# Two rows of the first layer's v tile per convolution step, turned tiles copied earlier, and a looser wait on GpSimd

### Which function is being tuned?

```python
# layer 0: transposed attention over channels
qkv = einsum('bchw,oc->bohw', group_norm(x), w_qkv)        # 384 -> 1152 channels
qkv = depthwise_conv3x3(qkv, w_dw)
q, k, v = split(qkv, 3); q, k = l2norm(q), l2norm(k)        # 8 heads of 48 channels
attn = einsum('bhcn,bhdn->bhcd', q, k) * temperature
out = sum(a * (topk_softmax(attn, kk) @ v) for kk, a in ...)
x = x + einsum('bchw,oc->bohw', out, w_proj)
# layer 1: gated frequency-domain convolution
t = irfft2(rfft2(blocks_8x8(w_in @ group_norm(x))) * filt)
x1, x2 = split(depthwise_conv3x3(t), 2)
x = x + w_out @ (gelu(x1) * x2)
```

### What was edited?

The lead tile is convolved two rows at a time (256 columns a matmul) in steps 3, 6, 7 and 9 in place of one row in steps 2, 3, 4, 6, 7, 8, 9 and 10; its PSUM area and each copy double. In steps 14 and 17 ScalarE copies the turned piece ahead of the step's products, and in every other step behind them as before. GpSimd's addition waits for the last addition to the same tile, no longer for the one just before it on the engine.

```diff
-            LEAD_AT = [2, 3, 4, 6, 7, 8, 9, 10]
+            LEAD_AT = [3, 6, 7, 9]
+            LEADS = len(LEAD_AT)
...
+            KEPT_FIRST = (14, 17)
...
-            gram_ps, lead_ps = banks[:, 7, 0:PAIRS * HC], banks[:, 7, PAIRS * HC:PAIRS * HC + W]
+            gram_ps, lead_ps = banks[:, 7, 0:PAIRS * HC], banks[:, 7, PAIRS * HC:PAIRS * HC + 2 * W]
...
-                def convolve_lead(b, c, r):
-                    g = b * C + c
-                    if r == 0:
+                def convolve_lead(b, c, n):
+
+                    g, r = b * C + c, 2 * n
+                    if n == 0:
                         pe.wait_ge(u_written, g * STEPS + 2)
 
-                    after(pe, lead_kept, g * R + r)
...
+                    after(pe, lead_kept, g * LEADS + n)
...
-                        last = nc.tensor.matmul(lead_ps, lead_diag[:, i, :], u[:, LEAD, r + tap // 3, tap % 3:tap % 3 + W],
+                        last = nc.tensor.matmul(image(lead_ps), lead_diag[:, i, :],
+                                                u[:, LEAD, r + tap // 3:r + 2 + tap // 3, tap % 3:tap % 3 + W],
                                                 start=(i == 0), stop=(i == len(LEAD_TAPS) - 1))
...
-                    nc.scalar.copy(lead_y[:, r * W:(r + 1) * W], lead_ps).then_inc(lead_kept, 1)
+                    nc.scalar.copy(lead_y[:, 2 * n * W:2 * (n + 1) * W], lead_ps).then_inc(lead_kept, 1)
...
-                        for e, i, back in PRODUCT_AT.get(j, []):
+                        d, i, back = TURN_AT.get(j, (0, 0, 0))
+                        kept = at(b, c, back) if j in TURN_AT else None
+                        if kept and j in KEPT_FIRST:
+                            keep_turned(*kept, d, i)
+                        for e, n, back in PRODUCT_AT.get(j, []):
                             if at(b, c, back):
-                                pool_product(*at(b, c, back), e, i)
+                                pool_product(*at(b, c, back), e, n)
                         if j in LEAD_AT:
                             keep_lead(b, c, LEAD_AT.index(j))
-                        if j in TURN_AT:
-                            d, i, back = TURN_AT[j]
-                            if at(b, c, back):
-                                keep_turned(*at(b, c, back), d, i)
-                                if i == 0:
-                                    square(*at(b, c, back), d)
+                        if kept and j not in KEPT_FIRST:
+                            keep_turned(*kept, d, i)
+                        if kept and i == 0:
+                            square(*kept, d)
...
-                        after(pool, pooled, n)
+                        if i:
+                            pool.wait_ge(pooled, nth_added(b, c, e, i - 1) + 1)
```

More of the change, by code:

```diff
@@ L550, in carry_lead @@
                 def carry_lead(b, c):
-                    sp.wait_ge(lead_ready, (b * C + c + 1) * R)
+                    sp.wait_ge(lead_ready, (b * C + c + 1) * LEADS)
                     sp.wait_ge(products, nth_added(b, c, LEAD, len(LEAD_ADDED) - 1) + 1)
@@ L608, in project @@
                     last.then_inc(up_ready, 1)
-                def convolve_lead(b, c, r):
-                    g = b * C + c
-                    if r == 0:
+                def convolve_lead(b, c, n):
+                    g, r = b * C + c, 2 * n
+                    if n == 0:
                         pe.wait_ge(u_written, g * STEPS + 2)
-                    after(pe, lead_kept, g * R + r)
-                    if first_chunk(b, c) and r == 0:
+                    after(pe, lead_kept, g * LEADS + n)
+                    if first_chunk(b, c) and n == 0:
                         pe.wait_ge(gram_cleared, 1)
-                    if r == 0:
+                    if n == 0:
                         after(pe, gram_added, g - 1)
                     for i, tap in enumerate(LEAD_TAPS):
-                        last = nc.tensor.matmul(lead_ps, lead_diag[:, i, :], u[:, LEAD, r + tap // 3, tap % 3:tap % 3 + W],
+                        last = nc.tensor.matmul(image(lead_ps), lead_diag[:, i, :],
+                                                u[:, LEAD, r + tap // 3:r + 2 + tap // 3, tap % 3:tap % 3 + W],
                                                 start=(i == 0), stop=(i == len(LEAD_TAPS) - 1))
@@ L632, in turn, with multiply_gram @@
                     last.then_inc(turned_ready, 1)
-                def multiply_gram(b, c, p, lead_rows):
+                def multiply_gram(b, c, p, leads):
                     g = b * C + c
@@ L640, in multiply_gram @@
                         pe.wait_ge(gram_cleared, 1)
-                    pe.wait_ge(lead_kept, lead_rows)
+                    pe.wait_ge(lead_kept, leads)
                     for r in range(R):
@@ L663, in chunk @@
                             if at(b, c, back):
-                                multiply_gram(*at(b, c, back), p, (b * C + c) * R + sum(n < j for n in LEAD_AT))
+                                multiply_gram(*at(b, c, back), p, (b * C + c) * LEADS + sum(n < j for n in LEAD_AT))
                         if j in TURN_AT:
@@ L673, in _ @@
                     turn(*end, 3, i)
-                multiply_gram(*end, 1, B * C * R)
+                multiply_gram(*end, 1, B * C * LEADS)
                 for d in (4, 5):
@@ L677, in _ @@
                         turn(*end, d, i)
-                multiply_gram(*end, 2, B * C * R)
-                multiply_gram(*end, 3, B * C * R)
+                multiply_gram(*end, 2, B * C * LEADS)
+                multiply_gram(*end, 3, B * C * LEADS)
             @block.scalar
@@ L771, in keep_turned, with keep_lead @@
                                    ).then_inc(turned_kept, 1)
-                def keep_lead(b, c, r):
+                def keep_lead(b, c, n):
                     g = b * C + c
-                    act.wait_ge(lead_ready, g * R + r + 1)
-                    if r == 0:
+                    act.wait_ge(lead_ready, g * LEADS + n + 1)
+                    if n == 0:
                         after(act, v_stored[0], g * 16)
-                    nc.scalar.copy(lead_y[:, r * W:(r + 1) * W], lead_ps).then_inc(lead_kept, 1)
+                    nc.scalar.copy(lead_y[:, 2 * n * W:2 * (n + 1) * W], lead_ps).then_inc(lead_kept, 1)
                 def chunk(b, c, s):
@@ L842, in convolve @@
                         if i == 0 and e == LEAD:
-                            pool.wait_ge(lead_kept, (g + 1) * R)
+                            pool.wait_ge(lead_kept, (g + 1) * LEADS)
                         elif i == 0:
```

### Where does the old version spend its time?

One profiled execution on the slowest core, in us unless ns is written; L12 is line 12 of the kernel. 1 busy time (PEld: TensorE's weight loads), 2 busy tenths in 40 slices (PEclk: granted clock), 3 DMA queues, 4 the chain that ended last, 5 costly groups with the idle time before them and its releaser, 6 DMA issues. The chain is left out here.

```text
span 3734.7 us, 57781 instructions
## 1 busy us (share of the span) xinstructions
PE 3368.3 (90%) x20584; PEld 2679.9 (72%) x20584; DVE 3274.5 (88%) x3386; ACT 2807.7 (75%) x3929; POOL 2894.4 (78%) x1288
## 2 busy tenths in 40 slices
PE   0599999999999999999999769999999998999996
PEld 0487777777777777777777648887777775777773
DVE  6779999999998999999999966665699999799998
ACT  0179999999998999999999922222788886788884
POOL 1169989999999999898999845655688887788884
PEclk9999999999999999999999879999999999999998
DMA  9712122121214122212211169998133333333332
GB/s 368 281 42 81 66 76 83 67 76 66 74 66 113 66 77 71 77 66 76 83 66 58 39 215 377 386 374 341 70 150 152 152 149 124 129 128 144 138 135 106
DMA packets 207773, 504.66 MB, mean 135 GB/s; under 512 B 13413, under 2 KB 96437, under 8 KB 207157
## 3 DMA queue, kind: packets, MB, share of 16 engines
q1 hardware_dynamic: 183572, 439.23, 32.2%
q10 hardware_dynamic: 16768, 58.83, 3.9%
q0 software_dynamic: 7200, 3.54, 0.5%
HBM read 310.45 MB, written 155.71 MB: 125 GB/s over the span
## 5 line engine op out<-in xcount | busy, mean ns | idle before, releaser
L899 DVE SCALAR_TENSOR_TENSOR banks<-u,taps,banks 128x1024 f32<-128x1024 f32 x1344 | 1647.7, 1284 | 106.6 <-ACT banks L726 100.7
L850 POOL TENSOR_TENSOR pool_y<-pool_y,product 128x1024 f32<-128x1024 f32 x512 | 1225.7, 2394 | 155.1 <-ACT product L726 93.7
L1705 POOL TENSOR_TENSOR p_x<-p_x,f_product 128x1024 f32<-128x1024 f32 (+1 forms) x272 | 616.5, 2267 | 188.1 <-ACT f_product L1619 143.3
L726 ACT ACTIVATE product<-u,taps 128x1024 f32<-128x1024 f32 x640 | 732.0, 1170 | 6.2 <-POOL pool_y L850 6.2
L606 PE MATMUL banks<-x_high,wq_high 128*128 128x512 f32 x1728 | 727.0, 421 | 0.0
L606 PE MATMUL banks<-x_high,wq_low 128*128 128x512 f32 x1728 | 685.0, 396 | 0.0
L606 PE MATMUL banks<-x_low,wq_high 128*128 128x512 f32 x1728 | 684.3, 396 | 0.0
L1759 DVE SCALAR_TENSOR_TENSOR banks<-f_u,taps,banks 128x1024 f32<-128x1024 f32 (+1 forms) x510 | 627.5, 1230 | 14.1 <-ACT banks L1619 4.1
L715 ACT ACTIVATE u<-banks,bias 128x512 f32<-128x512 f32 x576 | 405.7, 704 | 137.5 <-PE banks L606 137.5
L606 PEld LDWEIGHTS banks<-x_low,wq_high 128*128 128x128 f32 x1728 | 326.5, 189 | 79.9
L1233 POOL TENSOR_TENSOR low<-loaded,high 128x1024 fp32r<-128x1024 f32 x96 | 228.7, 2410 | 191.2 <-ACT high L1173 191.2
(11 more groups left out here) (209 smaller groups left out, 6391.5 us busy)
## 6 DMA issues: line engine op xcount, KB each, us to landing
st_x<-in_x SPq DMA_DIRECT2D x32, 1536.0 KB, 11.4
loaded<-v_scratch SPq DMA_DIRECT2D x32, 1536.0 KB, 12.9
p_x<-in_x SPq DMA_DIRECT2D x32, 1536.0 KB, 15.3
x_scratch<-p_x ACTq DMA_DIRECT2D x32, 1536.0 KB, 12.9
loaded<-x_scratch SPq DMA_DIRECT2D x32, 1536.0 KB, 9.7
p_x<-x_scratch SPq DMA_DIRECT2D x30, 1536.0 KB, 6.8
out<-p_x SPq DMA_DIRECT2D x30, 1536.0 KB, 5.6
a_x<-in_x SPq DMA_DIRECT2D x29, 1536.0 KB, 7.3
```

Source lines behind the costliest of these rows:

```text
L726: return nc.scalar.activation(image(to), shifted(t, tap), ACT.Copy, scale=taps[:, t, tap:tap + 1])
L850: nc.gpsimd.tensor_tensor(to, to, product[:, ADDED.index((e, i)) % PRODUCTS], ALU.add).then_inc(pooled, 1)
L899: nc.vector.scalar_tensor_tensor(image(to), shifted(t, tap), taps[:, t, tap:tap + 1], image(acc[d % 2]), ALU.mult, ALU.add).then_inc(done, 1)
L1705: nc.gpsimd.tensor_tensor(to, to, product[:, i % PRODUCTS, 0:height(c) * W], ALU.add).then_inc(pooled, 1)
```

### What were the times without the change?

| | |
|---|---|
| median of three runs | 3726.02 us |
| profiled execution, its own time | 3736.47 us |
| its span | 3734.7 us |
| busy over the span: PE, DVE, ACT, POOL | 90%, 88%, 75%, 78% |
| busy in 900 to 1000 us: PE, DVE, ACT, POOL | 93.5, 97.3, 95.4, 92.3 us of 100 |
| granted clock in 900 to 1000 us | 1.00 |
| same centre tap of two neighbouring chunks starts at | 900.93 and 961.28 us, 60.35 apart |

### What did the forecast say?

No engine bounded the first layer alone; TensorE and ScalarE handed each other the lead. Terms of 1.5, 0.8 and 1.5 us a chunk, not fully additive, were taken as 1.2 us times 32 chunks, 38 us: 3688 us, range 3655 to 3722.

### Faster or slower?

New time over old: 0.9826, so faster.

The kernel takes 3664.55 us after the change (3659.96 to 3667.19), beside 3726.32 us before in the same comparison: a ratio of 0.9826, 95% interval 0.9804 to 0.9847. That is 61.8 us, or 61.8 / 32 = 1.93 us a chunk. The forecast was 3688 us with a range of 3655 to 3722.

What follows compares the result with a forecast made beforehand.

Steps and rivals of the forecast that it cites:

- removed hand-overs of v rows: First layer, TensorE waiting for v row copies: eight hand-overs a chunk become four, removing most of 24.6 us, 1.5 us a chunk.
- Two rows in one pass cost 2.2 us instead of 2.4: TensorE's v row matmuls: one two-row pass replaces two single-row passes, an estimate that saves 0.8 us a chunk on TensorE.
- Copying the turned tile before the product: ScalarE's turned copies: frees TensorE's next turn one product earlier; most of 19.3 us goes, but where TensorE has slack.
- GpSimd's additions save 1.5 us a chunk: GpSimd: ten additions a chunk no longer chain, spacing 2.36 instead of 2.51 us; GpSimd, full to about 58 us, stops being next.
- Steps 6 to 10 now carry six rows instead of five: Steps where ScalarE already waits for TensorE: not all savings add up, so 1.2 us a chunk was taken.
- the possible 2.9 us a chunk: Most a chunk of about 60 us could save, given VectorE's floor of 57.5 us.
- The strongest way to the other side: Two-row blocks in steps 6, 7, 9 delay projections; VectorE's centre waits grow 0.6 us a chunk, 3745 us; slower 0.07.

### Why was the prediction right, and what its sum had too small?

The main cause: single v rows in steps 2, 3 and 4 made TensorE wait in steps 3, 4 and 5 until ScalarE had finished the step before (0.36 us, 0.86 us and 1.26 us in one chunk; 2.12 us in all without the 0.36 us that stand before a gram product anyway), so TensorE entered its heavy steps 6 to 12 with nothing in hand. There ScalarE waited for every projection, wrote the centre taps late, and VectorE, which has the most work, stood idle. After the change, with two rows at a time in steps 3, 6, 7 and 9, TensorE starts the gram product of step 5 2.94 us ahead of ScalarE's eviction of that step in place of 0.30 us behind it, steps 5 to 13 take 26.20 us in place of 28.49 us, and VectorE's idle time before its taps falls from 106.6 to 49.6 us. With the two-row steps alone of the change the kernel took 3670.24 us against 3728.2 us, 58.0 us of the whole change's 61.8 us, and the median chunk 58.19 us in place of 60.35 us.

Each step of the prediction in short, and what became of it:

- The kernel gets faster, by removed hand-overs of v rows: right, and the largest term, as forecast. TensorE's wait for v copies ahead of v rows fell from 24.6 to 3.9 us in 960 us. The term of 1.5 us a chunk came from these 24.6 us alone and left out the gram product of step 5, which waited another 13.1 us for v copies (0.8 us a chunk); that wait is gone too. What counts is which copy TensorE waits for, and not how many there are: with the same four two-row passes but the first in step 4, the kernel took 3752.47 us against 3729.43 us before, slower, as TensorE stopped 1.98 us in step 3 and 1.12 us more than its usual 0.36 us in step 5; with the passes in steps 2, 3, 6 and 7, where no copy holds the gram product of step 5, it took 3679.37 us.

- Two rows in one pass cost 2.2 us instead of 2.4, which saves 0.8 us a chunk on TensorE: 2.16 us against 2.44 us, 1.1 us a chunk, a little more than estimated. But saved work is not saved time: with the same steps and matmuls of one row each the kernel took 3676.91 us, only 6.7 us (0.2 us a chunk) more than with two-row matmuls.

- Copying the turned tile before the product removes a wait where TensorE has slack: right. Alone it gave 3729.50 us against 3728.2 us, nothing, though the 19.3 us of waits for turned copies in 960 us went.

- GpSimd's additions save 1.5 us a chunk and it stops being next in line: the spacing is nearly right (2.38 us where tiles alternate, 2.36 us said), but alone it gave 3724.46 us against 3728.2 us, a ratio of 0.9991 (0.9982 to 1.0001), since GpSimd then waits 60.0 us for products in place of 37.8 us. GpSimd was not next in line, except once: at the change from the first image to the second ScalarE waited 4.83 us for it, with the looser wait alone 2.20 us, and that chunk fell from 66.43 to 62.79 us.

- Steps 6 to 10 now carry six rows instead of five, so I take 1.2 us of the possible 2.9 us a chunk: this is the mis-sized step. The change gave 1.93 us a chunk, and 2.2 us between two chunks in the steady part. The discount looked at the rows in those steps alone and not at how far ahead TensorE comes into them. Three two-row passes there hold TensorE 3 x 2.16 = 6.48 us and five single rows 5 x 1.22 = 6.10 us, 0.38 us more, while TensorE enters with 2.94 + 0.30 = 3.24 us more lead. The ceiling was also off: VectorE's work fills 58.13 us a chunk, not 57.5 us, so 2.2 us was all there was, and the steady part took it all. The two errors have opposite signs, so the forecast came out nearer than its discount deserved.

- The strongest way to the other side: the pairs in steps 6, 7 and 9 delay the projections, 3745 us: those pairs did no harm here: ScalarE waited 0.4 us in 960 us for two-row passes. With the first pair in step 4 and the pairs of steps 6, 7 and 9 unchanged it waited 13.4 us for such passes and the time was 3752.47 us, so the danger was real, but it hung on the step of the first pair.

What stays open: the whole change is 5.7 us faster than the two-row steps alone, but the ratios to before, 0.9826 (0.9804 to 0.9847) and 0.9840 (0.9824 to 0.9857), overlap. One trace of each puts 4.0 us of it into the chunk at the change of images (62.29 us in place of 66.33 us), the place where GpSimd's looser wait alone also won 3.6 us; in the steady part the two differ by 0.06 us a chunk (58.13 and 58.19 us). What the turned copies add was not settled. Nor was it tried whether the stop in step 3 or the one in step 5 costs more when the first two-row pass moves to step 4.

### What carries over to other kernels?

Where two engines pass small buffers to each other in fixed step order, look at which step of the other's list each wait refers to: a wait for what the partner does at the end of the step just before ties the two together, and the price shows up several steps later, on a third engine (here VectorE's centre taps). Put such a hand-over two steps away from its use, above all ahead of a stretch where the producer is the heavier one. Time saved on an engine that already waits for others lengthens its wait, and GpSimd's 37.8 us became 60.0 us; it paid where another engine waited for GpSimd, which was at one chunk of 32.

### What was not expected of the hardware?

- The v tile's 40 matmul records a chunk make the kernel 58 us faster than before or 23 us slower, by the step in which ten of them stand (3670.24 and 3752.47 us). Neither TensorE's busy time (3334.3 and 3334.5 us) nor its clock tells it: the mean granted clock was 0.981 with the first pair in step 3 and 0.982 with it in step 4.
- An f32 matmul record of 256 columns takes 0.216 us in the stream (2.16 us / 10), one of 128 columns 0.122 us (1.22 us / 10): twice the columns at 1.77 times the time.
